# Cross-attention inside a fused transformer layer: the first pair's attention products move from behind the next batch's scores to ahead of them

**Trace summary.** The page is one execution under the profiler, slowest core; times in us unless marked ns, Lnnn a source line. Parts: engine busy times, 40 slices in busy tenths (PEclk is TensorE's granted clock), DMA queues, the critical chain, the costliest instruction groups (busy, mean ns, idle before and its releaser), DMA issues. The chain is left out here.

```text
span 778.2 us, 26293 instructions
## 1 busy us (share of the span) xinstructions
PE 704.4 (91%) x10502; PEld 550.8 (71%) x10502; DVE 582.8 (75%) x1184; ACT 429.5 (55%) x1085; POOL 336.0 (43%) x687
## 2 busy tenths in 40 slices
PE   5899889998999999979999899999886879999997
PEld 4546668787787787868878778788775656666664
DVE  4467587887988878868888797886556647788883
ACT  3344466674766666647666576674323545555552
POOL 1122353543354435334353435443315257866542
PEclk9999899999999999989999999999998899999999
DMA  8994445545556456454664555631613996544420
GB/s 277 296 234 101 132 142 159 178 143 152 162 155 194 143 159 184 140 141 147 170 183 143 164 164 152 181 122 28 232 41 103 366 393 242 170 154 140 146 97 5
DMA packets 114378, 129.07 MB, mean 166 GB/s; under 512 B 14479, under 2 KB 81295, under 8 KB 114257
## 3 DMA queue, kind: packets, MB, share of 16 engines
q1 hardware_dynamic: 108192, 111.12, 48.2%
q0 software_dynamic: 5520, 16.26, 6.0%
q10 hardware_dynamic: 544, 0.00, 0.0%
HBM read 114.77 MB, written 14.42 MB: 166 GB/s over the span
## 5 line engine op out<-in xcount | busy, mean ns | idle before, releaser
L918 ACT ACTIVATE prob<-scores,negmax 128x257 f32<-128x257 f32 x256 | 118.3, 475 | 106.1 <-DVE negmax L1118 106.1
L1373 POOL COPY plast<-prob 128x2 f32<-128x2 f32 x128 | 24.1, 189 | 210.4 <-ACT prob L918 209.0
L560 PE MATMUL stage_banks<-qkv_hi,operand_hi 128*128 128x398 f32 x256 | 100.3, 392 | 0.2 <-DVE operand_lo L1122 0.2
L561 PE MATMUL stage_banks<-qkv_lo,operand_hi 128*128 128x398 f32 x256 | 89.0, 348 | 2.1 <-issue 2.1
L562 PE MATMUL stage_banks<-qkv_hi,operand_lo 128*128 128x398 f32 x256 | 89.1, 348 | 0.0
L1118 DVE TENSOR_REDUCE negmax<-scores 128x2 f32<-128x514 f32 x128 | 82.5, 686 | 8.7 <-PE scores L626 8.7
L1108 DVE STREAM_TRANSPOSE k_t<-keys 128x512 f32<-128x512 f32 x128 | 82.6, 685 | 2.6 <-DMA keys<-in_ctx 2.6
L1670 PE MATMUL stage_banks<-w_all,hidden 128*128 x184 | 82.8, 592 | 0.6 <-ACT hidden L1723 0.6
L636 PE MATMUL scores<-consts,prob 128*128 128x128 f32 x512 | 78.6, 278 | 1.4 <-ACT prob L918 1.0
L1766 DVE TENSOR_TENSOR w_lo<-w_all,w_hi 128x512 fp32r<-128x512 f32 x89 | 75.4, 906 | 0.2
L1113 DVE COPY prob_t<-scores 128x512 f32<-128x512 f32 x64 | 43.1, 674 | 39.5 <-PE scores L636 39.5
(11 more groups left out here) (262 smaller groups left out, 1649.5 us busy)
## 6 DMA issues: line engine op xcount, KB each, us to landing
keys<-in_ctx SPq DMA_DIRECT2D x256, 128.0 KB
context<-in_ctx SPq DMA_DIRECT2D x64, 512.0 KB, 4.0
w_all<-in_L_ffn_W SPq DMA_DIRECT2D x16, 1024.0 KB, 10.9
b<-in_L_ffn_b SPq DMA_DIRECT2D x23, 256.0 KB
norm_scratch<-norm SPq DMA_DIRECT2D x16, 256.0 KB, 3.2
x_tile<-in_x SPq DMA_DIRECT2D x8, 256.0 KB, 2.9
x_pair<-in_x SPq DMA_DIRECT2D x8, 256.0 KB, 3.0
x_scratch<-x_tile SPq DMA_DIRECT2D x8, 256.0 KB, 2.2
```

The costliest lines, as they stand in the source:

```text
L560: pe.matmul(to, op_hi[op][:, c, :], w_hi[name][:, c, columns], start=(c == 0), stop=False)
L561: pe.matmul(to, op_hi[op][:, c, :], w_lo[name][:, c, columns], start=False, stop=False)
L918: act.activation(prob[pair][:, gg, :], scores[:, g, 0:J], ACT.Exp, bias=negmax[b % 2][:, g:g + 1], accum_out=sums[t % 2][:, g, bl:bl + 1]) ...
```

**Old kernel.**

- median of three runs: 781.83 us (777.88 to 782.9)
- the profiled execution: 780.07 us, span 778.2 us
- granted clock of TensorE, mean: 0.98
- TensorE matmul busy: 704.4 us (91%)
- VectorE busy: 582.8 us (75%)
- ScalarE busy: 429.5 us (55%)
- GpSimd busy: 336.0 us (43%)
- attention products (line 650): 4096 records, 19.1 to 541.9 us

**Computes.**

```python
def _L0_xattn_ref(x, context, W_out, b_out, heads):      # heads = 16, d = 32
    q = x.reshape(b, i, heads, d).transpose(0, 2, 1, 3)
    k = context.reshape(b, j, heads, d).transpose(0, 2, 1, 3)
    v = k
    sim = jnp.einsum('bhid,bhjd->bhij', q, k) * scale
    attn = jax.nn.softmax(sim, axis=-1)
    out = jnp.einsum('bhij,bhjd->bhid', attn, v)
    out = out.transpose(0, 2, 1, 3).reshape(b, i, dm)
    return out @ W_out.T + b_out
x = x + _L0_xattn_ref(_layernorm(x, axis=-1), ctx_1024, ...)
x = x + _L0_attn_ref(_layernorm(x, axis=-1), ...)
x = x + _L0_ffn_ref(_layernorm(x, axis=-1), ...)
```

**Patch.** Pair 0 of batch b is attended on step 10 of batch b, behind `turn_prob` of both pairs and ahead of the stages of step 10; pair 1 stays on step 0 of batch b+1, behind the scores. One stage falls on step 10: the last part of the self-attention's output projection, in one batch of four. In the other batches the scores of batch b+1 follow directly.

```diff
--- before.py
+++ after.py
@@ -73,7 +73,7 @@
 KEYS_AT = (6, 6)
 KEYS_LOAD_AT = 1
 TURN_P_AT = (6, 7)
-ATTEND_AT = (11, 11)
+ATTEND_AT = (10, 11)
 KEEP_AT = (6, 7)
 
 DVE_PROB = (1,)
```

**Forecast.** TensorE was taken to set the pace: 781.8 + 6 (switches of tile shape) + 1 (later scores) - 2 (filled score waits) = about 787 us, 80% between 780 and 793.

**After the run.** New time over old: 1.0077, so slower.

| | before | after |
|---|---|---|
| median | 780.58 us (20 runs) | 787.09 us (20 runs) |
| ratio, 95% interval | | 1.0077 [1.0053, 1.0101] |
| the profiled execution's span | 778.2 us | 782.7 us |
| a tile of 44 steps where nothing unusual happens | 30.57 us | 31.33 us |

The change costs about 6 us (the interval times 780.58 is 4.1 to 7.9 us). Two of the 20 runs after were slow (1687.34 and 793.41 us), and the ratio leaves them out: the median of the other 18 is 786.56 us. The last line of the table is the distance between the self-attention scores (line 779) of one tile and the next, at the value that recurs most: before, five of 13 tiles lie between 30.56 and 30.58 us; after, ten of 13 between 31.28 and 31.41. It is the sharpest measure of the steady work. In what follows such a tile is called undisturbed.

A forecast was written before the change was run, and what follows sets the result against it.

The forecast's parts named there:

- added switch: TensorE, per batch: four switches of tile shape instead of three, about 0.10 us each, about 6 us in all.
- later scores: Scores start some 0.35 us later; 5 us more at soft_block waits, most given back at norm_w, 1 us left.
- gain of 2 us: Scores' own waits on TensorE, 3.5 us in all, could be filled by an earlier attention block: 2 us at most.
- the case that later scores are paid in full: Alternative at the soft_block waits: nothing given back, 792 us; slower by over 1% was given 0.29.
- What bounds the kernel: Batches 0 to 63: TensorE sets the pace, busy nearly throughout, 6.4 to 9.0 us a batch; no work removed.

**Why the prediction was right.**

The prediction was about 787 us, made of 6 us for an added switch of tile shape in each batch, 1 us left of later scores after most of 5 us is given back, and 2 us of gain. The forecast was 5 us more than the 781.8 us of its start. Measured were 787.09 us, by the ratio 6 us (4.1 to 7.9) more than before. The direction, the limiting engine and the size of the whole were right. That the sum met the time so closely is luck: the later scores cost 4 us more than it allowed, nearly all of the gain of 2 us stayed away, and stalls that the sum did not know fell away and gave about as much back. The steady work alone grew by 9.9 us in 13 tiles, which would be 790 to 791 us, close to the 792 that the prediction gave for the case that later scores are paid in full.

1. **What bounds the kernel: right.** TensorE was busy for 704.4 us before and 704.9 after. The steady tile of 44 steps went from 30.57 to 31.33 us.

2. **The added switch, called 0.10 us in every batch, 6 us in all: the total is about right, not how it is made up.** In three batches of four the early block stands directly ahead of the scores. With the early block in these batches only, a tile took 30.74 us, so one such split costs 0.06 us. In the fourth the block stands between dense products of the self-attention's output projection, which makes two switches more and not one, as the prediction had counted; there it costs 0.20 us (the early block in this batch only: a tile of 31.12 us, 0.55 more, of which 0.34 is wait). A tile pays 0.17 + 0.20 = 0.37 us by these two variants and 0.41 in the change's own profile, 5 us over the 13 tiles and 6 over 16. With blocks detached in three batches and no score later, a tile took 31.63 us, of which 0.83 us were detachment (0.28 a block). Entering another shape shows as 0.28 us between starts where 0.18 is usual. The Trainium skill, "TensorEngine Tiling (Array Packing)", section "Key Properties", says that a change of tiling mode drains TensorE; the trace agrees, with about 0.10 us at the entry. In the three batches a split cost less than a switch, as the scores behind an attention block took less: 0.14 us a tile.

3. **Later scores: the delay is right (0.35 us), that it is mostly given back is wrong.** Behind the later scores TensorE waits for soft_block, the self-attention's probabilities placed by ScalarE, and then for norm_w, a normalised tile. The prediction counted 5 us more at the first and most of it given back at the second. Each soft_block wait grew from 1.10 to 1.44 us, 4.9 us in all, and norm_w gave back 0.5. I had looked at the slack of VectorE (0.25 us) and of ScalarE (0.32 us) and left out GpSimd, which stands between them. It works out the root of one normalisation behind that of another, and the first hangs on VectorE's work behind the maximum of the scores. VectorE, GpSimd and the last dense product of TensorE before the change:

```profile
365.32 0.69 DVE L1035 BATCH_NORM_STATS2 stats_r<-x_pair 128x6 f32<-128x512 f32 x1
366.05 0.40 PE L562 MATMUL stage_banks<-xout_hi,operand_lo 128*128 128x512 f32 x1
366.39 0.22 POOL L1350 TENSOR_SCALAR rstd_r<-mean_var_r 128x1 f32<-128x1 f32 x1 [2.86 <-issue]
367.21 0.69 DVE L1035 BATCH_NORM_STATS2 stats_s<-x_tile 128x6 f32<-128x512 f32 x1
367.94 0.18 DVE L1037 BATCH_NORM_AGGREGATE mean_var_s<-stats_s 128x2 f32<-128x6 f32 x1
368.22 0.23 POOL L1350 TENSOR_SCALAR rstd_s<-mean_var_s 128x1 f32<-128x1 f32 x1
369.19 0.27 POOL L1354 TENSOR_SCALAR shift_s<-rstd_s,mean_var_s 128x1 f32<-128x1 f32 x1
```

   and after it, where the same dense work ended 2.17 us earlier on the time axis (last product's start at 363.88 instead of 366.05 us):

```profile
363.48 0.69 DVE L1035 BATCH_NORM_STATS2 stats_r<-x_pair 128x6 f32<-128x512 f32 x1
363.88 0.40 PE L562 MATMUL stage_banks<-xout_hi,operand_lo 128*128 128x512 f32 x1
364.55 0.22 POOL L1350 TENSOR_SCALAR rstd_r<-mean_var_r 128x1 f32<-128x1 f32 x1 [3.17 <-issue]
365.04 0.69 DVE L1035 BATCH_NORM_STATS2 stats_s<-x_tile 128x6 f32<-128x512 f32 x1
365.76 0.18 DVE L1037 BATCH_NORM_AGGREGATE mean_var_s<-stats_s 128x2 f32<-128x6 f32 x1
366.37 0.23 POOL L1350 TENSOR_SCALAR rstd_s<-mean_var_s 128x1 f32<-128x1 f32 x1
367.34 0.27 POOL L1354 TENSOR_SCALAR shift_s<-rstd_s,mean_var_s 128x1 f32<-128x1 f32 x1
```

   Counted from that product, stats_s and mean_var_s are where they were (1.16 and 1.88 us), while stats_r (-0.73 to -0.40), rstd_r (0.34 to 0.67), rstd_s (2.17 to 2.49) and shift_s (3.14 to 3.46) are all a third of a microsecond later. Before, rstd_s began 0.10 us after mean_var_s was ready, after the change 0.43 us; what stayed fixed is its distance of 1.83 us from rstd_r, the work of GpSimd in between. GpSimd's queue carried the delay past the slack, so TensorE paid it in full. This is read from the two traces; no run moved the work of GpSimd away. With both pairs ahead of the scores, no switch added and the scores 0.7 us later, the waits grew by 10.2 us over 15 and the time by 7.8 us (2.3 to 13.4).

4. **The gain of 2 us at the scores' own waits: 1 us at most.** They summed to 3.5 us before. After, waits of 1.3 us for data stand at the scores and 1.2 us at the attention products in front of them: a wait for the same probabilities just meets another instruction first. Only one of 0.9 us, for keys that VectorE transposes, is gone, and 0.5 us with nothing named behind it is new there.

5. **What the sum lacked: stalls of TensorE with no semaphore behind them.** The steady cost is 0.76 us a tile, 9.9 us in 13 tiles, more than the 6 us measured. Before the change both profiles hold stalls of 2.6 to 2.9 us near 180 and 340 us, behind the same instruction each time, and one of 1.7 to 2.3 us near 434; after it the first two are gone in both. Above their steady tiles the profiles of before lost 11.9 and 15.5 us, those of after 3.3 and 1.8. What that gave back offsets part of the steady cost. A 16 KB packet of the instruction queue lies at each of these stalls; 60 such packets fall in the 13 tiles. That the moved blocks shifted where TensorE's supply of instructions falls against its work is my reading of this, and no run shows it. The Trainium skill, "Runtime: NRT & Kernel Launch", section "Instruction fetch mechanics", says that the sequencer fetches 16 KiB blocks of 256 instructions by its own DMA queue and that crossing a boundary is mostly hidden. The packets agree with the size, and most have no stall beside them, but these three do.

**Main cause, as shown.** The slowdown has two steady parts. The scores ahead of the soft_block wait come 0.35 us later (0.34 us a tile, about 5 us in all), and attention blocks are split (0.37 to 0.41 us a tile, 5 to 6 us). Early blocks only in the batch ahead of that wait gave a tile of 31.12 us and a ratio of 1.0063 [1.0029, 1.0097]; early blocks only in the other three gave 30.74 us and 1.0004 [0.997, 1.0037]. So one batch of four carries most of the loss, 0.55 of 0.76 us a tile. Neither part is the whole: with both pairs ahead of the scores and no switch added a tile took 0.83 us more, and with blocks apart and no score later 1.06. The two parts exceed the measured 6 us, and stalls that fell away are what the profiles show on the other side.

**What stays open.** How large the give-back is in the unprofiled runs: in the profiles the difference of stalls is 8.6 to 13.7 us, which with 9.9 us of steady cost would leave about nothing in these tiles, while the timed runs show 6 us. Four profiles are too few to settle that. The timed runs tell a part of it. In 23 runs of the kernel before the time rises as the mean granted clock falls, from 778.14 us at 0.985 to 789.57 us at 0.970, which is 7.7 us for 0.01 by a straight line through them. Their mean is 0.977, that of the 18 runs after, taken at another time, 0.981, so by an estimate 2 to 3 us of what was given back is less time at the lower clock. By the same estimate the variant with early blocks in three batches (0.981) costs 2 to 3 us at equal clock, as its tiles say, and not the 0.3 us of its time. Nor was it tried whether the fetch of instructions makes these stalls, and why one packet should and another not; that is only argued.

**What to carry to other kernels.**

When work is moved ahead of something that starts a chain over other engines, follow the chain through every in-order queue, the slow side engine's too: slack of two engines is worth nothing if the third between them has none. Move it only where the chain ends in no wait of the engine that sets the pace; here three batches of four could have it for 0.06 us each, and the fourth cost 0.55. And keep small products of one shape together: cut off between dense products, a block of 32 cost 0.20 to 0.28 us more.

**What the runs showed of the hardware that was not expected.**

- TensorE stood still for 2.6 to 2.9 us behind the same instruction in two executions of one program, with no semaphore behind it and one 16 KB instruction packet beside it; with 32 of the 64 attention products moved, two of the three places had no stall in either profile.
- A stall can cost more than its length: within one of 2.7 us the granted clock fell, it was 0.57 over the 7 us behind it, and that tile was 5.55 us longer than an undisturbed one. In the same profile the clock stayed at full speed through stalls of 2.60 and 1.71 us.
- Splitting an attention block around scores of 32x32 tiles costs 0.06 us, around dense 128x128 products 0.20 to 0.28 us.
